# Attention loop: three moves on TensorE, VectorE and ScalarE around the scores and the projection

### What is the reference?

```python
h = _L0_tok_ref(x, ln1_g, ln1_b, W_proj, b_proj, ln2_g, ln2_b, cls_token, pos_emb)
h = jnp.concatenate([h, txt], axis=1)
h = h + _L0_attn_ref(_layernorm(h), w_attn, w_proj)
h = h + _L0_ffn_ref(_layernorm(h), gate_w, w1, b1, w2, b2)

def _L0_attn_ref(x, w_attn, w_proj):              # 16 heads of 16
    q, k, v = jnp.split(jnp.einsum('btc,oc->bto', x, w_attn), 3, axis=-1)
    attn = jnp.einsum('bhqd,bhkd->bhqk', q, k) * DK ** (-0.5)
    attn = softmax(where(triu(ones((t, t)), k=1), -inf, attn))
    out = jnp.einsum('bhqk,bhkd->bhqd', attn, v)
    return jnp.einsum('btc,oc->bto', out.transpose(0, 2, 1, 3).reshape(b, t, c), w_proj)

def _L0_ffn_ref(x, gate_w, w1, b1, w2, b2):
    expert_idx = argmax(softmax(x @ gate_w))      # one of 8 experts for each token
    # out = probability of that expert * (gelu(x @ w1[e] + b1[e]) @ w2[e] + b2[e])
```

### What was edited?

- The two transposes of x2 write into the first 228 columns of `OX` and not of `A`, and wait for the reciprocal of the sums of the image before (which reads `OX`); ScalarE's copy reads them there. The logits no longer wait for the reciprocal themselves.
- TensorE does the q and k of the next image right behind these transposes, ahead of the projection and the logits, and not behind them.
- VectorE takes the second maximum ahead of the product `oT`, and not behind it.
- Of the four copies of transposed probabilities from PSUM, the third is made by VectorE, between the layer-norm statistics (`bn_stats`) and the copy of the logits, and not by ScalarE. It has its own semaphore.

```diff
--- before.py
+++ after.py
@@ -282,6 +282,7 @@
         exp_done = sem("exp_done")
         pT_ps = sem("pT_ps")
         pT_copied = sem("pT_copied")
+        pT2_copied = sem("pT2_copied")
         sums_ps = sem("sums_ps")
         pv_ps = sem("pv_ps")
         rsum_done = sem("rsum_done")
@@ -683,7 +684,7 @@
                     act.wait_ge(x2T_ps, r + 1)
                     if not early(r, 1):
                         act.wait_ge(logit_ps, r)
-                    act.activation(x2T[:, :, :], A[:, 0:EC * T].rearrange("p (k t) -> p k t", k=EC),
+                    act.activation(x2T[:, :, :], OX[:, 0:EC * T].rearrange("p (k t) -> p k t", k=EC),
                                    ACT.Copy).then_inc(x2T_copied, 1)
                 if f is not None:
                     exponentiate(0)
@@ -692,7 +693,6 @@
                     exponentiate(2)
                     exponentiate(3)
                     copy_pT(1)
-                    copy_pT(2)
                     copy_pT(3)
                 if n is not None:
                     copy_q(n)
@@ -853,7 +853,8 @@
 
 
                 pe.wait_ge(chosen_done, 1)
-                pe.wait_ge(pT_copied, NG * B)
+                pe.wait_ge(pT_copied, 3 * B)
+                pe.wait_ge(pT2_copied, B)
                 pe.matmul(bank[4][0:T, 0:B * X], before[:, :], picks, start=True, stop=False)
                 for d in range(1, B):
                     pe.matmul(bank[4][0:T, d * X:B * X], ones_bf[:, :], picks[:, 0:(B - d) * X],
@@ -881,14 +882,22 @@
                     ins.then_inc(pT_ps, 1)
 
                 def normed_T(r, par):
+                    if b is not None:
+                        pe.wait_ge(rsum_done, b + 1)
                     pe.wait_ge(x2n_ready, r + 1)
                     for k in range(EC):
-                        ins = pe.transpose(A[:, k * T:(k + 1) * T], x2[:, par, k * 128:(k + 1) * 128],
+                        ins = pe.transpose(OX[:, k * T:(k + 1) * T], x2[:, par, k * 128:(k + 1) * 128],
                                            ident[0:T, 0:T])
                     ins.then_inc(x2T_ps, 1)
 
+                def probs_copied(g):
+                    if g == 2:
+                        pe.wait_ge(pT2_copied, f + 1)
+                    else:
+                        pe.wait_ge(pT_copied, 3 * f + min(g, 2) + 1)
+
                 def next_mask(g):
-                    pe.wait_ge(pT_copied, NG * f + g + 1)
+                    probs_copied(g)
                     mask(g)
 
                 if f is not None:
@@ -905,6 +914,8 @@
                                 ins.then_inc(scores_ps, 1)
                 if r is not None and f is not None:
                     normed_T(r, par)
+                if n is not None:
+                    project_qk(n, 1 - par)
                 if b is not None:
                     pe.wait_ge(o_done, b + 1)
                     for k in range(EC):
@@ -915,14 +926,10 @@
                     if f is None:
                         normed_T(r, par)
                     pe.wait_ge(x2T_copied, r + 1)
-                    if b is not None:
-                        pe.wait_ge(rsum_done, b + 1)
                     for k in range(EC):
                         ins = pe.matmul(OX[0:T, LOGITS:LOGITS + X], x2T[:, k, :], gate_sb[:, k, :],
                                         start=(k == 0), stop=(k == EC - 1))
                     ins.then_inc(logit_ps, 1)
-                if n is not None:
-                    project_qk(n, 1 - par)
                 if f is not None:
                     probs_T(0)
                 if n is not None:
@@ -939,7 +946,8 @@
                     if n is not None:
                         for g in range(NG - 1):
                             next_mask(g)
-                    pe.wait_ge(pT_copied, NG * (f + 1))
+                    probs_copied(2)
+                    probs_copied(3)
                     if b is not None:
                         pe.wait_ge(resid_done, b + 1)
                         pe.wait_ge(rsum_done, b + 1)
@@ -1214,6 +1222,7 @@
                     dve.reciprocal(rsum, OX[:, EC * T:2 * EC * T]).then_inc(rsum_done, 1)
                 if f is not None and b is not None:
                     largest(0)
+                    largest(1)
                 if b is not None:
                     dve.wait_ge(pv_ps, b + 1)
                     dve.wait_ge(rsum_done, b + 1)
@@ -1224,7 +1233,7 @@
                 if f is not None:
                     if b is None:
                         largest(0)
-                    largest(1)
+                        largest(1)
                     subtract_largest(0)
                     largest(2)
                     subtract_largest(1)
@@ -1242,6 +1251,13 @@
                     dve.wait_ge(resid_done, b + 1)
                     dve.bn_stats(six2[:, 1 - par, :], res).then_inc(ln2_chain, 1)
                     dve.wait_ge(ln2_chain, b + 1)
+                if f is not None:
+                    dve.wait_ge(pT_ps, NG * f + 3)
+                    if not early(f, 1):
+                        dve.wait_ge(pv_ps, f)
+                    dve.tensor_copy(probsT[:, 2, :, :, :],
+                                    bank[4][0:T, 0:HG * T].rearrange("p (c v t) -> p c v t", c=EC, v=2))\
+                       .then_inc(pT2_copied, 1)
                 if r is not None:
                     keep_logits()
                 if b is not None:
```

### What did one profiled run look like?

How to read it: one execution, slowest core, us unless ns; L and a number is a source line. 1 busy time by engine, 2 the same in 40 slices (tenths; PEclk the granted TensorE clock), 3 DMA queues, 4 the chain that set the end, 5 groups by cost and what they waited for, 6 DMA issues and landing times.

```text
span 405.7 us, 9594 instructions
## 1 busy us (share of the span) xinstructions
PE 354.2 (87%) x3339; PEld 306.0 (75%) x3339; DVE 288.3 (71%) x536; ACT 202.1 (50%) x490; POOL 107.8 (27%) x176
## 2 busy tenths in 40 slices
PE   4979889999999999999986316999999999999992
PEld 3656667777777777777754316999999999999991
DVE  1964878887777777777774753478787878787881
ACT  1552255555555555555551211556575757575750
POOL 4542422221111111111001050034332434234312
PEclk9999999999999999999995555999999999999997
DMA  6571169900000000000000349656665656664200
GB/s 175 139 244 57 40 231 348 305 28 25 24 23 23 19 15 17 18 23 23 24 25 25 127 156 358 212 175 246 188 236 189 231 197 221 206 212 142 66 0 0
DMA packets 24997, 50.87 MB, mean 125 GB/s; under 512 B 2206, under 2 KB 15239, under 8 KB 24847
## 3 DMA queue, kind: packets, MB, share of 16 engines
q1 hardware_dynamic: 21351, 42.15, 31.5%
q0 software_dynamic: 2816, 7.64, 5.5%
q10 hardware_dynamic: 808, 0.79, 0.7%
HBM read 44.37 MB, written 7.21 MB: 127 GB/s over the span
## 4 chain that ended last, share of the span: by engine, by line
PE 70%; DVE 13%; DMA 7%; issue 4%; POOL 3%; SPq 1%; ACT 1%; DVEq 1%; POOLq 0%
PE bank L1014 18%; PE bank L1027 14%; PE bank L835 6%; PE bank L880 6%; PE bank L911 4%; PE bank L952 4%; PE bank L847 4%; PE bank L901 3%; DMA work<-token_rows,from_row 3%; PE bank L841 3%; PE bank L959 3%; DMA experts<-in_x_dram 2%; DMA patch_rows<-experts 2%; DVE work L1222 2%; DVE smax L1200 1%
## 5 line engine op out<-in xcount | busy, mean ns | idle before, releaser
L1014 PE MATMUL bank<-work,w_ring 128*128 128x128 f32 x704 | 84.7, 280 | 0.0
L1014 PEld LDWEIGHTS bank<-work,w_ring 128*128 128x128 f32 x704 | 83.3, 197 | 0.0
L720 ACT ACTIVATE w_up<-experts 128x1024 fp32r x42 | 42.1, 1050 | 50.0 <-PE bank L1027 40.4
L732 ACT ACTIVATE work<-bank,b1T 128x128 f32<-128x128 f32 x176 | 49.9, 365 | 24.9 <-PE bank L1014 24.9
L679 ACT ACTIVATE w_ring<-w_ring 114x456 f32<-114x456 f32 x64 | 35.6, 579 | 33.4 <-DVE w_ring L1207 33.3
L1355 DVE TENSOR_TENSOR w_low<-experts,w_up 128x1024 fp32r<-128x1024 f32 x42 | 49.5, 1219 | 0.6 <-issue 0.6
L1027 PE MATMUL bank<-w_up,act_up 128*128 128x256 f32 x168 | 49.2, 293 | 0.0
L557 POOL DMA_INDIRECT work<-token_rows,from_row x22 | 23.2, 1055 | 95.4 <-DVE work L1368 91.1
L1027 PE MATMUL bank<-w_up,act_low 128*128 128x256 f32 x168 | 47.5, 282 | 0.0
L1027 PE MATMUL bank<-w_low,act_up 128*128 128x256 f32 x168 | 47.4, 282 | 0.0
L1200 DVE TENSOR_REDUCE smax<-bank 114x4 f32<-114x456 f32 x64 | 39.9, 624 | 6.2 <-PE bank L901 6.2
(11 more groups left out here) (162 smaller groups left out, 597.0 us busy)
## 6 DMA issues: line engine op xcount, KB each, us to landing
w_ring<-in_L_ffn_w_dram SPq DMA_DIRECT2D x22, 1024.0 KB, 5.0
experts<-in_L_ffn_w_dram SPq DMA_DIRECT2D x8, 1024.0 KB, 11.9
token_rows<-work SPq DMA_DIRECT2D x16, 228.0 KB
experts<-in_x_dram SPq DMA_DIRECT2D x3, 576.0 KB, 6.7
rows_room<-in_txt_dram SPq DMA_DIRECT2D x1, 1232.0 KB
attn_w<-in_L_ffn_b_dram SPq DMA_DIRECT2D x1, 1024.0 KB, 6.3
experts<-in_L_tok_W_proj_dram ACTq DMA_DIRECT2D x2, 384.0 KB, 5.9
experts<-in_L_attn_w_attn_dram SPq DMA_DIRECT2D x1, 768.0 KB, 4.5
```

Source lines behind the costliest of these rows:

```text
L720: act.activation(w2_up[:, part, :], w2_sb[:, bass.ds(e, 1), part, :], ACT.Copy)\
L732: ins = act.activation(actT[:, par, c, :], bank[2 * par + c // 4][:, c % 4 * 128:(c % 4 + 1) * 128], ACT.Gelu, bias=b1T[:, bass.ds(e * FC ...
L1014: ins = pe.matmul(bank[2 * par + n][:, j * 128:(j + 1) * 128], w1_now[:, slot, c, f * 128:(f + 1) * 128], blkT[:, par, c, :], start=(c == ...
```

### What were the times without the change?

| what | value |
|---|---|
| time, median of 3 (lowest to highest) | 406.82 us (405.67 to 409.65) |
| the profiled execution's own time, its span in the trace | 407.71 us, 405.7 us |
| busy over the span: PE, PEld, DVE, ACT, POOL | 354.2, 306.0, 288.3, 202.1, 107.8 us |
| one step of the attention loop, 161.97 to 172.72 us: length | 10.75 us |
| busy in it: PE, DVE, ACT, POOL | 10.04, 8.02, 5.87, 1.96 us |
| granted TensorE clock in it | 1.00 |
| reciprocal of the sums (L1214, DVE), mean | 1580 ns |

### Did it help?

Run time went down by 2.5%.

The changed kernel takes 396.1 us in the median of four executions against 406.25 us (the three executions of before and a fourth): a ratio of 0.9754, with a 95% interval of 0.9714 to 0.9794.

A forecast was written before the change was run, and what follows sets the result against it. The prediction took TensorE to bound the attention loop at 10.74 us a step; about 0.55 us saved in each of 14 steps, 7.7 us, gave 399.2 us, between 396.5 and 403.8 us.

The forecast's parts named there:

- the hole: TensorE's wait for VectorE's product at the projection, after the scores: 0.66 us a step, to go entirely under q and k.
- the forecast's second hole: The softmax sums' wait of about 0.3 us for ScalarE's last probability copy; the change was to gain 0 to 0.1 us.
- TensorE's round: TensorE's work for one step of the attention loop after the change, put at about 10.15 us.
- waits between them: Waits between TensorE and VectorE, whose steps are nearly equal, as x2 transposes now wait for the reciprocal: 0.1 us off.
- VectorE's round: VectorE's step from the end of one reciprocal, with the added copy of about 0.6 us, put at about 10.1 us.
- 14 steps: Attention steps counted as gaining, of fifteen with a projection beside scores, as the first few carry extra VectorE statistics: 7.7 us.
- routing and experts: The parts of the kernel called the routing and the experts: claimed to be unmoved by the change.
- The strongest way to a slower kernel: VectorE limits the attention loop, all old waits kept: 8.02 + 0.62 + some 2.55, 11.2 us a step, about 413 us.

### Why the prediction had the mechanism right and the size too small

**The main cause.** Putting q and k of the next image behind the scores took the stall of TensorE out of every step in which it waited for VectorE's product. The runs show it by removals from the changed kernel: with only the probability copy put back on ScalarE, a steady step stayed at 9.84 us and the kernel took 395.66 us (ratio 0.9711, 0.9656 to 0.9765, to the kernel before); with the second maximum alone put back, the later steps averaged 9.80 us and the kernel took 396.92 us, so that move has no part that shows; with the second maximum and q and k put back, a step took 10.72 us and the kernel 406.31 us (0.9991, 0.9956 to 1.0025). The last two differ in the place of q and k alone. The slow one still had the other bank for the x2 transposes and the copy on VectorE, so these two together give nothing without the move of q and k. The bank was not tried by itself; it frees the columns of `A` that q and k are written to, so that they can follow the transposes at once.

**The stall was priced by its wait alone: the step of the forecast that failed.** The forecast took 0.66 us for the hole, the idle time of the matmul row, less 0.1 us, so 0.55 us a step; measured, a steady step lost 0.96 us. The wait went as forecast: it is gone. But the projection behind the stall also took longer from end to end. The chain of before, one step, with the stall and the pieces that the table needs (1222 is VectorE's product, 911 the projection, 880 the probability transposes, 847 the masks, 952 the sums):

```profile
164.62 0.40 DVE work L1222
...
165.06 1.12 PE bank L911 x4
...
168.37 0.39 PE bank L880 x4
...
169.82 1.17 PE bank L880 x12
170.99 0.70 PE bank L847 x3
171.69 0.04 issue
171.74 0.98 PE bank L952 x16
```

One step of before against one of after, 157.69 to 167.47 us of its chain:

| part of the step | before, us | after, us | change |
|---|---|---|---|
| scores | 1.01 | 0.97 | -0.04 |
| end of the scores to the next large matmul, x2 transposes in it | 0.97 | 0.35 | -0.62 |
| projection | 1.12 | 0.87 | -0.25 |
| q and k | 1.88 | 1.79 | -0.09 |
| probability transposes | 1.56 | 1.63 | +0.07 |
| three masks | 0.70 | 0.76 | +0.06 |
| wait and softmax sums | 1.02 | 0.92 | -0.10 |

The changes sum to -0.97 us, and the steps measure 10.74 and 9.78. The stall and the projection make up 0.87 us of it. Why q and k are 0.09 us shorter in their new place was not tested: behind the logits they took 1.88 us also in the run with the old order, and no wait stands right before them there. The same four matmuls of the projection take 1.12 us behind a wait and 0.87 us in a stream. This belongs to the wait and not to the new order, for the changed kernel has both: in its last two projections, which wait again, it takes 1.12 us (the granted clock at the first of them was 1.00, as in the steps before).

```profile
199.33 1.12 PE L922 MATMUL bank<-attn_w,work 128*114 128x256 f32 x4 [1.20 <-DVE work L1231]
...
207.63 1.12 PE L922 MATMUL bank<-attn_w,work 128*114 128x256 f32 x4 [1.40 <-DVE work L1231]
```

In the timeline a streamed projection reads 1.03 us, since its first matmul begins 0.1 us or more before the work ahead of it ends; the chain counts only what it adds, 0.87 us. A hint lay in the profile of before: the weight-load row of the projection waited 11.4 us in 13 steps, 0.88 us each, and the matmul row 8.6 us, 0.66 each.

```profile
PEld bank L911 <- DVE work L1222: 11.4, 13, 0.9
```

The product is the operand that is loaded into the array as weights, and the load waits for it. The 0.88 us is close to the 0.87 us that came out of the stall and the projection together. That the late load is the reason is argued from this, not tested. The weight-load row is no price in general: the forecast's second hole, about 0.3 us a step before the softmax sums, was read from it, and there, where the awaited operand is the one that streams and not the weights, the matmuls and the wait before them gave 0.10 us, and undoing the copy cost 0.05 us a step. The forecast's 0 to 0.1 us for it held.

The Trainium skill, in "Perfetto Trace Analysis", section "Identifying the Most-Contended Engine", calls the matmul busy time a poor measure of how close TensorE is to its limit, because pipelined instructions look smaller in the trace. The trace agrees that it is a poor measure: before, TensorE was busy 10.04 of 10.75 us, which leaves 0.71 us, and 0.96 us came out of the step with the same matmuls, of which TensorE is busy for 9.78 us after.

**Both rounds were summed too long.** The forecast put TensorE's round (its work from one step to the next, laid end to end) at 10.15 us and VectorE's at 10.1, and took 0.1 us off for waits between them. From the old step of 10.74 us that leaves 0.49 us and not the 0.55 us it went on with, which is the 0.66 us hole less 0.1. A TensorE round of 10.15 us is the old step less 0.59 us, not even the whole hole, so it still holds the long projection. VectorE's round cannot be shorter than what it waits for, and its new copy waits for transposes that stand behind the projection. Measured, both rounds are 9.78 us: TensorE is busy for all of it, and VectorE for 8.47 us, with 0.93 us behind GpSimd and 0.19 us twice behind TensorE, for the scores and for the transposes. That VectorE would nearly become the limit was right: the reciprocal starts as soon as VectorE has written the normalised x2, as these lines of the timeline show (1272 is x2, 1222 the reciprocal, 889 the x2 transposes). It ends at 158.49 us, 0.1 us before the transposes that wait for it.

```profile
156.31 0.70 DVE L1272 TENSOR_SCALAR work<-work,mv,rs 114x256 f32<-114x256 f32 x1 [0.93 <-POOL rs L490]
...
156.92 1.57 DVE L1222 RECIPROCAL work<-bank 128x228 f32<-128x228 f32 x1
...
158.60 0.41 PE L889 MATMUL bank<-ident,work 114*128 114x114 f32 x2
```

**The early steps: loss instead of a smaller gain.** The forecast counted 14 steps with a gain instead of 15, because the first few carry extra statistics on VectorE. In fact 11 gained. The step of the last image has no q and k to fill the hole with, and in the three steps from the scores of image 1 to those of image 4 the changed kernel lost time: 32.87 us against 31.83. There VectorE, with 1.3 us of statistics more, reaches the copy late, and TensorE stands before the third mask (line 847):

```profile
85.97 0.63 DVE L1258 COPY w_ring<-bank 114x456 f32<-114x456 f32 x1
...
86.66 0.40 PE L847 MATMUL bank<-mask_bf,ident_bf 114*114 114x456 bf16 x1 [1.16 <-DVE w_ring L1258]
```

The step before these, from image 0 to image 1, went the same way: 10.34 us against 10.10. With the copy back on ScalarE the three steps took 30.99 us and the one before them 10.13. So the copy on VectorE costs 1.88 + 0.21 us here and gives 108.47 - 107.72 = 0.75 us in the eleven later steps. In the loop of these profiles it is a loss of about 1.3 us, too little for the times to show: the two intervals overlap.

**The sum, corrected.** Eleven later steps gave 118.21 - 107.72 = 10.49 us, and the four early ones took 1.04 and 0.24 us back, which leaves 9.21 us; the forecast had 14 x 0.55 = 7.7. That it came so near is partly luck, for two errors worked against each other: 0.55 us in eleven steps, with the measured loss of the early ones, would have been 4.8 us. The measured 10 us, with an interval of 8.4 to 11.6 us (the ratio's, times 406.25 us), holds 9.21. The spans of the two profiled executions differ by more, 11.8 us, but 2.58 us of that lie behind the last scores. Whether the change moves this tail stays open, and with it the forecast that routing and experts would be unmoved. In the five profiles the tail goes with the copy: 197.16, 197.17 and 196.68 us in the three kernels that have it on VectorE, 199.74 and 199.18 us in the two that have it on ScalarE. But there is one profile of each, and executions of one and the same kernel differ about as much: the one with the copy back on ScalarE took 394.39 to 396.35 us in four, and the changed kernel 394.94 to 398.13 us.

**The other side.** The strongest way to a slower kernel, VectorE as the limit with all its old waits kept, about 11.2 us a step, did not come about: of the waits of before, the 1.2 us for the sums vanished and the one for the scores shrank from 0.46 to 0.19 us. Only the 0.93 us behind GpSimd stayed whole. The three early steps, at 10.96 us, show what that way looks like: there the chain runs over VectorE's maxima, subtractions, statistics and copy.

### What carries over to other kernels?

Independent work moved into a stall of the engine that bounds the loop can give more than the idle time of its row: here 0.87 us for a hole of 0.66. So compare the piece behind the stall with a streamed one of the same shape, and where the awaited operand is the one loaded as weights, look at the weight-load row too (0.88 us here). When pieces are summed to a new round, those measured behind a stall should be taken at their streamed length. Work handed to an engine that has room on average can still cost time in the few steps where that engine has none, so read those steps by themselves.

### What did the runs show of the hardware?

- Four matmuls (128x114 weights, 256 columns, float32) that take 0.87 us of the chain in a stream take 1.12 us behind a wait for their weight operand.
- Copies of 114x456 float32 from PSUM took 0.55 us alone on ScalarE, but 1.41 us for three back to back, 0.47 each; on VectorE one took 0.63 us.
- In the profile of before the granted clock fell during the last attention step: it was 1.00 (2.4 GHz) up to 212 us and 0.50 (1.2 GHz) from 213 us on, after TensorE had stood in four waits of 0.27 to 0.66 us for VectorE and ScalarE since the scores. In the profile of after it stood in four waits of 0.37 to 1.20 us there and stayed at 1.00 up to 209 us. The softmax sums of that step took 1.79 us; in the profile of after they took 1.02 us. Over the first 10.04 us of that step the mean was 0.83 before and 0.75 with the copy put back on ScalarE, and 1.00 in all three kernels with the copy on VectorE. These are the same kernels that have the long and the short tails; with one profile of each, it is not shown that the copy is the reason.
